# Distance 64 of a sparse attention: from lane-shifted operands on VectorE to shifted copies, with its sum on GpSimd

**Profiler page.** The page is one execution under the profiler, slowest core; times in us unless marked ns, Lnnn a source line. Parts: engine busy times, 40 slices in busy tenths (PEclk is TensorE's granted clock), DMA queues, the critical chain, the costliest instruction groups (busy, mean ns, idle before and its releaser), DMA issues.

```text
span 496.5 us, 7372 instructions
## 1 busy us (share of the span) xinstructions
PE 435.7 (88%) x2246; PEld 356.2 (72%) x2246; DVE 444.7 (90%) x526; ACT 227.0 (46%) x544; POOL 277.1 (56%) x214
## 2 busy tenths in 40 slices
PE   1499997899989999999999989799989799878980
PEld 1388864886657888888888867688878685635980
DVE  5999758968995999899949998999699999999997
ACT  1145546744334655555654644355546441541221
POOL 2230002645075738888888888878888895344000
PEclk9999999899999999999999999999999999998997
DMA  8946713809288429945996399749964994899923
GB/s 294 322 189 199 217 54 108 275 12 254 75 257 264 125 74 244 272 137 152 283 254 189 118 262 253 195 139 267 255 167 143 273 259 143 284 307 376 355 87 129
DMA packets 43978, 102.50 MB, mean 206 GB/s; under 512 B 6753, under 2 KB 23394, under 8 KB 42918
## 3 DMA queue, kind: packets, MB, share of 16 engines
q1 hardware_dynamic: 37222, 84.46, 56.7%
q0 software_dynamic: 6720, 17.58, 12.4%
HBM read 34.90 MB, written 20.71 MB: 112 GB/s over the span
## 4 chain that ended last, share of the span: by engine, by line
DVE 43%; PE 33%; issue 9%; DMA 8%; SPq 3%; ACT 3%; POOL 0%; DVEq 0%; POOLq 0%
PE bank_d L1055 11%; DVE sco L918 8%; PE bank_d L1064 7%; DMA vslots<-v 6%; DVE kslot L913 4%; PE bank_d L1125 4%; DVE vslots L978 3%; DVE acc L986 3%; PE q_ps L1064 3%; DVE part L974 2%; DVE part L978 2%; DVE vslots L1005 2%; DVE prod_a L913 2%; SPq L497 2%; PE bank_d L1053 2%
## 5 line engine op out<-in xcount | busy, mean ns | idle before, releaser
L1055 PE MATMUL bank_d<-w_e,tile_f 128*128 x560 | 144.4, 380 | 0.0
L619 POOL TENSOR_TENSOR acc<-acc,vslots 128x1024 f32<-128x1024 f32 x42 | 100.4, 2390 | 48.7 <-DVE vslots L978 47.6
L1055 PEld LDWEIGHTS bank_d<-w_e,tile_f 128*128 128x128 f32 x560 | 96.5, 190 | 8.4
L589 POOL DMA_INDIRECT xs<-normalised,reads x70 | 75.6, 1079 | 29.0 <-issue 14.1
L626 POOL DMA_INDIRECT routed<-ys,writes x70 | 74.3, 1061 | 20.3 <-issue 17.9
L978 DVE TENSOR_TENSOR vslots<-vslots,prb_ps 128x1024 f32<-128x1024 f32 x42 | 50.6, 1210 | 14.0 <-DMA vslots<-v 13.9
L913 DVE TENSOR_TENSOR kslot<-q_ps,kslot 128x1024 f32<-128x1024 f32 x48 | 58.4, 1216 | 0.7 <-DMA kslot<-rows 0.7
L918 DVE TENSOR_REDUCE sco<-kslot 128x64 f32<-128x1024 f32 x48 | 57.4, 1209 | 0.0
L1053 PE MATMUL bank_d<-brow,tile_row 128*128 128x256 f32 x140 | 53.3, 380 | 1.4 <-ACT tile_f L709 0.7
L727 ACT ACTIVATE ys<-bank_d,slot_w 128x256 f32<-128x256 f32 x70 | 33.2, 474 | 34.9 <-PE bank_d L1055 30.6
L605 POOL TENSOR_TENSOR vslots<-vslots,cst 128x560 f32<-128x560 f32 x8 | 14.9, 1867 | 54.2 <-DVE vslots L885 54.2
(11 more groups left out here) (177 smaller groups left out, 860.8 us busy)
## 6 DMA issues: line engine op xcount, KB each, us to landing
kslot<-rows SPq DMA_DIRECT2D x24, 448.0 KB
vslots<-v SPq DMA_DIRECT2D x21, 448.0 KB
rows<-in_x SPq DMA_DIRECT2D x16, 512.0 KB, 8.5
normalised<-rows SPq DMA_DIRECT2D x8, 512.0 KB, 3.0
w_e<-routed SPq DMA_DIRECT2D x4, 1024.0 KB, 7.0
kslot<-rows SPq DMA_DIRECT2D x8, 504.0 KB
kslot<-rows SPq DMA_DIRECT2D x8, 480.0 KB
w_e<-in_w SPq DMA_DIRECT2D x2, 1792.0 KB, 10.4
```

The lines of the kernel that those rows point to most:

```text
L589: pool.indirect_dma_start(xs[:, m % XR, :], None, xn_dram, bass.IndirectOffsetOnAxis(ap=reads[:, m:m + 1], axis=0), bounds_check=NT * P - ...
L619: pool.tensor_tensor(dst, dst, src, ALU.add).then_inc(pv_added[b % 2], 1)
L1055: mm = pe.matmul(o, left(c), right(c), start=False, stop=c == CH - 1)
```

**Old kernel.**

- time, median of 3 runs: 497.66 us (497.25 to 498.74)
- the profiled execution, and its span: 498.26 us, 496.5 us
- TensorE busy: 435.7 us (88%)
- VectorE busy: 444.7 us (90%)
- ScalarE busy: 227.0 us (46%)
- GpSimd busy: 277.1 us (56%)
- mean granted TensorE clock: 0.986
- DMA moved: 102.50 MB, 206 GB/s in the mean
- chain that ended last: DVE 43%, PE 33%, issue 9%, DMA 8%, SPq 3%, ACT 3%

**Task.**

```python
xn = layernorm(x)                              # x is 8 x 512 x 256
q, k, v = split(xn @ W_qkv + b_qkv)            # 16 heads of 16
# fenwick mask, cut to the causal half: token t sees t and t-1, t-2, t-4, ... t-256
attn = softmax(where(mask, q @ k.T / 4, -inf))
s = (attn @ v) @ W_proj + b_proj
# routed experts: the best 2 of 7 for each token, and one shared expert
g = silu(shared(xn) + sum(combine[e] * expert[e](xn)))
out = x + s * g
```

**Patch.** Distance 64 joins the copied ones. SyncE copies its keys into `kslot` (7 instead of 6 per batch) and its values into `vslots`, each in two DMAs of 64 partitions; VectorE makes each product in one instruction over 128 partitions, in place in the slot; the value product is added to `acc` by GpSimd. The rings keep their sizes. The last batch, whose values are not copied, keeps its own way for the values and takes only the copied keys.

```diff
-WHOLE = 4
+WHOLE = 3
 NSH = ND - WHOLE
+NK = ND - HALF
...
-          16: ((0, 112),), 32: ((0, 96),)}
+          16: ((0, 112),), 32: ((0, 96),), 64: ((0, 64),)}
...
-            n = b * NSH + i - WHOLE + KS
-            if i >= WHOLE and n < B * NSH:
-                s += [("kshift", n // NSH, n % NSH + WHOLE)]
+            n = b * NK + i - HALF + KS
+            if i >= HALF and n < B * NK:
+                s += [("kshift", n // NK, n % NK + HALF)]
...
-                    if i == HALF:
-                        to = score_product(b, i)
-                        for into, source in halves(rows[:, b * TT:b * TT + TT + 1, :]):
-                            ins = dve.tensor_tensor(to[into, :], q_ps[into, :], source, ALU.mult)
-                        ins.then_inc(smul_done, 1)
-                    else:
-                        dve.tensor_tensor(score_product(b, i), q_ps[:, lo:TC], src, ALU.mult).then_inc(smul_done, 1)
+                    dve.tensor_tensor(score_product(b, i), q_ps[:, lo:TC], src, ALU.mult).then_inc(smul_done, 1)
...
-                    if i == HALF:
-                        for into, source in halves(vbuf[b % 2][:]):
-                            ins = dve.tensor_tensor(dst[into, :].rearrange("p (h n) -> p h n", n=DH),
-                                                    source.rearrange("p (h n) -> p h n", n=DH), p[into], ALU.mult)
-                        ins.then_inc(pv_done, 1)
-                    else:
-                        dve.tensor_tensor(dst.rearrange("p (h n) -> p h n", n=DH), src.rearrange("p (h n) -> p h n", n=DH),
-                                          p, ALU.mult).then_inc(pv_done, 1)
+                    dve.tensor_tensor(dst.rearrange("p (h n) -> p h n", n=DH), src.rearrange("p (h n) -> p h n", n=DH),
+                                      p, ALU.mult).then_inc(pv_done, 1)
```

More of the change, by code:

```diff
@@ L243, in plan @@
         if b == B:
-            s += [("kshift", 0, WHOLE + i) for i in range(KS)] + attention(0)
+            s += [("kshift", 0, HALF + i) for i in range(KS)] + attention(0)
     s += shared(0) + [("route",), ("rcount",), ("rexp",)] + shared(1) + [("weights",)]
@@ L467, in ring, with k_ring, landed @@
             return b * NSH + i - WHOLE
-        def landed(fills, n, size):
-            return 16 * sum(len(PIECES[DIST[WHOLE + j % NSH]]) + 1 for j in range(n % size, n + 1, size))
+        def k_ring(i, b):
+            return b * NK + i - HALF
+        def landed(first, n, size):
+            return 16 * sum(len(PIECES[DIST[first + j % (ND - first)]]) + 1 for j in range(n % size, n + 1, size))
         def near(b, i):
@@ L511, in _ @@
                     b, i = a
-                    n = ring(i, b)
-                    if i == WHOLE:
+                    n = k_ring(i, b)
+                    if i == HALF:
                         drained(sp, *(("k", b, t) for t in range(TT)))
@@ L519, in _ @@
                         m = n - KS
-                        sp.wait_ge(sred_done, m // NSH * ND + m % NSH + WHOLE + 1)
+                        sp.wait_ge(sred_done, m // NK * ND + m % NK + HALF + 1)
                     shift(kslot[:, n % KS, :], rows[:, b * TT:(b + 1) * TT + 1, :], DIST[i], k_in[n % KS])
@@ L613, in _ @@
                     b, i = a
-                    lo = DIST[i] if i < WHOLE and i != HALF else 0
+                    lo = DIST[i] if i < WHOLE else 0
                     pool.wait_ge(pv_done, b * ND + i + 1)
@@ L846, in over_heads @@
                 return a.rearrange("p (h a) -> p h a", a=1)
-            def halves(a):
-                h = P // 2
-                return (slice(h, P), flat(a[0:h, 1:TT + 1, :])), (slice(0, h), flat(a[h:P, 0:TT, :]))
             def score_product(b, i):
-                if i < WHOLE:
+                if i < HALF:
                     return prod[i % 2][:, 0:TC - DIST[i] // P * C]
-                return kslot[:, ring(i, b) % KS, :]
+                return kslot[:, k_ring(i, b) % KS, :]
             for kind, *a in PLAN:
@@ L893, in _ @@
                     b, i = a
-                    lo = DIST[i] // P * C if i < WHOLE else 0
+                    lo = DIST[i] // P * C if i < HALF else 0
                     if i == 0:
@@ L897, in _ @@
                         drained(dve, *(("k", b, t) for t in range(TT)))
-                    if i < WHOLE:
-                        used = b * ND + i - 1 if i >= 2 else (b - 1) * ND + i + 3
+                    if i < HALF:
+                        used = b * ND + i - 1 if i == 2 else (b - 1) * ND + HALF - i
                         if used > 0:
@@ L903, in _ @@
                     else:
-                        n = ring(i, b)
-                        dve.wait_ge(k_in[n % KS], landed(PIECES, n, KS))
+                        n = k_ring(i, b)
+                        dve.wait_ge(k_in[n % KS], landed(HALF, n, KS))
                         src = kslot[:, n % KS, :]
-                    if i == HALF:
-                        to = score_product(b, i)
-                        for into, source in halves(rows[:, b * TT:b * TT + TT + 1, :]):
-                            ins = dve.tensor_tensor(to[into, :], q_ps[into, :], source, ALU.mult)
-                        ins.then_inc(smul_done, 1)
-                    else:
-                        dve.tensor_tensor(score_product(b, i), q_ps[:, lo:TC], src, ALU.mult).then_inc(smul_done, 1)
+                    dve.tensor_tensor(score_product(b, i), q_ps[:, lo:TC], src, ALU.mult).then_inc(smul_done, 1)
                 if kind == "sred":
                     b, i = a
-                    first = DIST[i] // P * HEADS if i < WHOLE else 0
+                    first = DIST[i] // P * HEADS if i < HALF else 0
                     dve.wait_ge(smul_done, b * ND + i + 1)
@@ L965, in _ @@
                             if b or i > 1:
-                                dve.wait_ge(*(sums(b - 1, HALF) if i == 1 else sums(b, i - 1)))
+                                dve.wait_ge(*(sums(b - 1, WHOLE - 1) if i == 1 else sums(b, i - 1)))
                             dst = part[:, 0:TC - DIST[i] // P * C]
@@ L969, in _ @@
                         n = ring(i, b)
-                        dve.wait_ge(v_in[n % VS], landed(PIECES, n, VS))
+                        dve.wait_ge(v_in[n % VS], landed(WHOLE, n, VS))
                         src = dst = vslots[:, n % VS, :]
-                    if i == HALF:
-                        for into, source in halves(vbuf[b % 2][:]):
-                            ins = dve.tensor_tensor(dst[into, :].rearrange("p (h n) -> p h n", n=DH),
-                                                    source.rearrange("p (h n) -> p h n", n=DH), p[into], ALU.mult)
-                        ins.then_inc(pv_done, 1)
-                    else:
-                        dve.tensor_tensor(dst.rearrange("p (h n) -> p h n", n=DH), src.rearrange("p (h n) -> p h n", n=DH),
-                                          p, ALU.mult).then_inc(pv_done, 1)
+                    dve.tensor_tensor(dst.rearrange("p (h n) -> p h n", n=DH), src.rearrange("p (h n) -> p h n", n=DH),
+                                      p, ALU.mult).then_inc(pv_done, 1)
                     if dve_adds(b, i) and i:
-                        lo = DIST[i] if i < WHOLE and i != HALF else 0
+                        lo = DIST[i] if i < WHOLE else 0
                         dve.wait_ge(pv_done, b * ND + i + 1)
@@ L990, in _ @@
                     n = DIST[i] // P
-                    slot = (B - 2) * NSH + 1 + i
+                    slot = (B - 1) * NSH - VS + i
                     if i == 0:
@@ L997, in _ @@
                     if i < VS:
-                        dve.wait_ge(*sums(B - 2, WHOLE + 1 + i))
+                        dve.wait_ge(*sums(B - 2, ND - VS + i))
                     else:
@@ L1149, in _ @@
                     i = a[0]
-                    d, slot = DIST[i], (B - 2) * NSH + 1 + i
+                    d, slot = DIST[i], (B - 1) * NSH - VS + i
                     if i == 0:
```

**Effect.** Run time went up by 1.9%.

The changed kernel takes 507.8 us in the median (506.3 to 509.0, 4 runs) beside 498.2 us (497.3 to 500.1, 4 runs) for the kernel before: a ratio of 1.0187, with a 95% interval of 1.0145 to 1.0229. It is slower, by 9.6 us. The profiled execution took 506.33 us, with a span of 504.5 us against 496.5 us.

A forecast was written before the change was run, and what follows sets the result against it. The prediction took GpSimd, full in the middle stretch, to pace the batches: 12.6 us for five added sums, less 4 from an earlier start and 3 in the last batch, is 5.6 us later, 503 us, range 495 to 510 us.

The forecast's parts named there:

- VectorE is not what sets the end, though it looks full: Between 200 and 250 us VectorE looks like the limit, 46.8 of 50 us, but GpSimd, also full, paces the batches.
- GpSimd is full in the middle, and its sums come on top: Batches 2 to 6: GpSimd has no slack, so five of its seven added sums make that stretch 12.6 us later.
- VectorE's saving brings the full stretch forward by 4 us: First two batches: GpSimd has slack, and VectorE's saving of 1.2 + 3.7 us starts the full stretch perhaps 4 us earlier.
- The last batch wins back 3 us: Last batch's scores, beside the last sums of values: up to 3.7 us won back, of which 3 were counted.
- The sum: Whole kernel: 12.6 - 4 - 3 = 5.6 us later, giving 503 us.
- The saving in the middle turns into waits for value slots: Middle batches: the time VectorE saves becomes waits for value slots; no separate size given.
- The way to the other side: Tiles' gathers run ahead, batches follow VectorE, a third of 26.9 us reaches the end: 489 us; chance of faster 0.2.

**Why the prediction was right in its direction, and where its sum failed.**

The main cause is GpSimd's queue. The change gives it seven more sums of 2.38 us, in the same order as the gathers and scatters of the experts. With the sum of distance 64 put back on VectorE alone, and everything else as changed, the kernel took 499.1 us instead of 507.8 us, beside 498.3 us before in the same runs. With only the values copied and summed by GpSimd it took 505.7 us; with only the keys copied, and no sum moved, 498.4 us. So it is shown that the sums cost the time. By which way it reaches the end is read from the traces: the last scatter comes later, and the loads of routed results with it, and the last batch's copies go out right behind these loads.

Two other causes do not fit. A value slot is filled again only after its sum, so a later sum could hold back the copies of values; but up to 402 us VectorE waited 15.1 us for value copies with the sums on GpSimd, and 16.0 us with them on VectorE, while its waits for q were 23.1 and 13.9 us. And TensorE's mean granted clock was 0.969 after the change and 0.986 before; but with only the values copied the loss was there at 0.979, and one run of the kernel before took 498.3 us at 0.973.

- **VectorE is not what sets the end, though it looks full.** Right. Its busy time fell by 30.0 us (26.9 were forecast), and its waits for q, key copies and value copies rose by 40.3 us. Even with the sums left on VectorE, which still saved 21 us of its busy time (444.7 to 423.7), the time was that of before, 1.0021 times (0.9990 to 1.0052).
- **GpSimd is full in the middle, and its sums come on top.** Right in mechanism, too large in size. The forecast was five sums of 2.52 us ahead of the last scatter, 12.6 us. Between the kernels with the sum on VectorE and on GpSimd, the last scatter moved by 7.5 us (412.4 to 419.9 us). Added up over GpSimd's timeline from 150 us to that point, five more sums cost 12.1 us, but the gathers took 2.7 us less in total and the gaps 1.8 us less; why they did, no run shows. That GpSimd hardly pauses between its instructions held from 200 us on, where no gap exceeds 0.31 us.
- **VectorE's saving brings the full stretch forward by 4 us.** Right: with both copies and no added sum the last scatter ended 4.8 us earlier than before (412.4 against 417.2 us), and in the changed kernel the masking of the third batch, near 195 us, began 4.8 us earlier. So the last scatter came 2.7 us later in all, and not 8.6 us.
- **The last batch wins back 3 us.** This is the step that failed, by its sign. From the last scatter to the end the kernel took 84.6 us instead of 79.3 us, 5.3 us more, of which 4.2 us lie ahead of the masking of the last batch's scores (30.4 instead of 26.2 us). VectorE's shorter work in the last batch became waits: from 400 us on it waited 15.2 us for copies, 0.7 us before. Four key slots are filled ahead, so the fifth to seventh copied distance are loaded within the batch, now three keys instead of two. The first of them goes out right behind 3 MB of routed and shared results that SyncE issues only after the last scatter, and took 11.6 us from its issue to its use; before, it went out 9.4 us after the first of these loads, and VectorE did not wait for it. I had read the last scatter as what releases the tail's loads, and not seen that the last batch's copies would go out together with them.
- **The sum.** Forecast 12.6 - 4 - 3 = 5.6 us, 503 us; the traces show 7.5 - 4.8 + 5.3 = 8.0 us of span, and the runs 507.8 us. A GpSimd term that was too large and a last batch of the wrong sign partly made up for each other, so that 503 us came as near as it did is in part luck.
- **The saving in the middle turns into waits for value slots.** Only in small part. Up to 402 us the waits for value copies rose from 13.9 to 15.1 us, those for key copies from 0 to 8.6 us, and those for q, TensorE's work, from 7.1 to 23.1 us.
- **The way to the other side**, that the batches follow VectorE and a third of its saving arrives: not so. With the sums left on VectorE the last scatter did come earlier than before the change (412.4 against 417.2 us), but the end did not (499.1 against 498.3 us).

What stays open: why the stretch after the last scatter grows by 4 to 6 us when both keys and values are copied, and by at most 1.3 us when either is alone. In the changed kernel the third load of routed results also stood one distance earlier in the last batch; with these loads back in their old places the stretch was 83.7 us. With the copies moved ahead of the loads, the waits for copies fell to 5.2 us, but a wait for the routed results took their place and the kernel took 510.7 us, so this run does not give a price for the late copies.

The Trainium skill says in "GPSIMD Engine Reference", section 4.1 Engine selection, that a two-input elementwise operation is about two times slower on GpSimd than on VectorE. The traces agree: 2376 ns for the sum on GpSimd in the changed kernel, and 1225 ns for the same sum put back on VectorE. Here each of these sums also stands in the queue ahead of gathers and scatters. In "DMA: Bandwidth & Descriptors", section Queues, rings and completion order, the Trainium skill says that SyncE has one ring on each DMA engine, and that the entries of a ring are taken in order. The value copy issued at 437.4 us, 1.1 us behind a load of 1.5 MB, and used at 455.4 us, fits that, though no run here separates the ring's order from the busy engines (DMA share 1.03 between 440 and 460 us).

**What to carry to other kernels.**

An engine that is busy for 56% of the span can be full for 200 us of it, as GpSimd was here: look at the gaps between its instructions in the stretch that the change loads, and ask what else stands in that queue. Work moved to it delays what stands behind in program order, here a scatter for which the loads of the last stage wait. And before counting on a saving on an engine that looks full, follow the waits of the last stage: here VectorE saved 30.0 us, and the end came 9.6 us later. Ask there, too, what goes out ahead of each copy: copies of half a megabyte right behind 3 MB of loads came late here.

**What the runs showed of the hardware that was not expected.**

In one stretch TensorE paid a second time for a late gather. The chain of the changed kernel around 345 us (start, us, what), and the granted clock of the stretches:

```profile
340.42 8.80 DMA xs<-normalised,reads
...
349.27 0.69 PE bank_d L1178 x2
349.96 0.43 PE q_ps L1047
350.38 3.30 PE q_ps L1051 x8
...
353.92 1.73 PE q_ps L1051 x8
```

```profile
core 0: us, PE busy (x) PEld busy (x) DVE busy (x) ACT busy (x) POOL busy (x), PEclk, DMA share, GB/s
330.00:340.00 10.00, 9.25 (x52) 7.49 (x51) 7.90 (x8) 5.18 (x14) 8.89 (x7) 1.00 0.98 268
340.00:349.00 9.00, 4.30 (x24) 3.17 (x22) 8.10 (x7) 2.69 (x8) 7.74 (x7) 0.87 1.04 276
349.00:354.00 5.00, 4.73 (x14) 3.91 (x15) 1.22 (x1) 2.40 (x3) 4.51 (x4) 0.56 1.05 233
```

After a stretch in which it was busy for 4.3 of 9 us, the granted clock was 0.56 in the mean of the next 5 us, for the most part its lower level of 1.2 GHz (0.50), and eight matmuls took 3.30 us; the next eight of the same form, from 353.9 us on at a clock of 1.00, took 1.73 us. These sixteen make the q for which VectorE then waits until 355.7 us, so one gather that was 8.8 us under way cost another 1.6 us, by the difference of the two.
